# A two-layer gated model with attention and experts: the softmax of the 16 DCA keys placed later, unused products added, LayerNorm statistics placed in attention's loop

**Profile.** One profiled execution on the slowest core, in us unless ns is written; L12 is line 12 of the kernel. 1 busy time (PEld: TensorE's weight loads), 2 busy tenths in 40 slices (PEclk: granted clock), 3 DMA queues, 4 the chain that ended last, 5 costly groups with the idle time before them and its releaser, 6 DMA issues.

```text
span 2289.1 us, 35010 instructions
## 1 busy us (share of the span) xinstructions
PE 1862.4 (81%) x9819; PEld 1170.9 (51%) x9840; DVE 1605.4 (70%) x1950; ACT 1199.4 (52%) x2085; POOL 1125.7 (49%) x588
## 2 busy tenths in 40 slices
PE   3796897897896997995978998984888888888783
PEld 1343564343553433562434556433777777777673
DVE  7996466995567995557994556514877777877783
ACT  1553364552464453554543542004787787877783
POOL 5460261560351650551630540675777777776663
PEclk8798699898698898797988897997999999999997
DMA  5000000000000000000000005113676676776546
GB/s 209 0 0 1 10 1 1 0 0 1 10 1 1 1 0 12 1 1 1 0 0 1 1 1 202 38 51 89 153 164 127 155 170 143 158 154 151 123 52 109
DMA packets 52523, 131.37 MB, mean 57 GB/s; under 512 B 11258, under 2 KB 11706, under 8 KB 51270
## 3 DMA queue, kind: packets, MB, share of 16 engines
q0 software_dynamic: 32048, 62.79, 15.7%
q1 hardware_dynamic: 20374, 67.28, 8.7%
HBM read 203.33 MB, written 51.08 MB: 111 GB/s over the span
## 4 chain that ended last, share of the span: by engine, by line
PE 17%; issue 9%; DVE 7%; SPq 7%; POOL 4%; ACT 3%; DVEq 2%; DMA 2%; ACTq 1%; POOLq 0%
PE ps L1154 7%; POOL listd L535 4%; ACT wgup L757 2%; PE ps L1015 2%; DVE arena L1360 2%; DVE arena L1357 2%; DVEq L1651 1%; PE ps L988 1%; DMA region<-in_w_gu 1%; SPq L433 1%; SPq L424 1%; SPq L435 1%; SPq L425 1%; SPq L434 1%; SPq L426 1%
## 5 line engine op out<-in xcount | busy, mean ns | idle before, releaser
L523 POOL TENSOR_TENSOR arena<-arena,prob_scale 128x992 f32<-128x992 f32 x128 | 235.0, 1840 | 490.9 <-DVE prob_scale L1482 490.9
L517 POOL TENSOR_TENSOR arena<-arena,Cr 128x2048 f32<-128x2048 f32 (+1 forms) x60 | 263.3, 4389 | 302.0 <-DVE arena L1360 299.3
L555 POOL DMA_INDIRECT out<-region,meta x127 | 289.1, 2276 | 164.0 <-ACT region L789 114.5
L1652 DVE TENSOR_TENSOR wgup<-region,wgup 128x1536 fp32r<-128x1536 f32 x127 | 223.2, 1758 | 129.9 <-issue 97.3
L1154 PE MATMUL ps<-wgup,GTp 128*128 128x384 f32 x1524 | 307.1, 350 | 2.0 <-DVE GTp L1642 2.0
L1154 PE MATMUL ps<-wdnp,aTp 96*128 96x512 f32 x762 | 216.5, 421 | 109.7 <-DVE aTp L1666 109.6
L1154 PEld LDWEIGHTS ps<-wgup,GTp 128*128 128x128 f32 x1524 | 268.4, 194 | 4.3 <-DVE GTp L1642 2.7
L902 PE MATMUL ps<-arena,ident 128*128 128x512 f32 x512 | 241.1, 614 | 8.0 <-DVE arena L1374 6.3
L1469 DVE TENSOR_REDUCE nm<-ps 128x2 f32<-128x992 f32 x128 | 151.7, 1188 | 105.4 <-PE ps L988 105.3
L757 ACT ACTIVATE wgup<-region 128x1536 fp32r x127 | 189.4, 1491 | 68.0 <-issue 30.3
L547 POOL DMA_INDIRECT region<-Hd,meta x127 | 200.8, 1581 | 42.5 <-issue 38.4
(11 more groups left out here) (276 smaller groups left out, 3290.2 us busy)
## 6 DMA issues: line engine op xcount, KB each, us to landing
region<-in_w_gu SPq DMA_DIRECT2D x127, 768.0 KB
region<-in_w_dn SPq DMA_DIRECT2D x127, 384.0 KB
out<-region SPq DMA_DIRECT2D x1, 4352.0 KB, 15.5
Hd<-arena SPq DMA_DIRECT2D x16, 256.0 KB, 6.8
out<-X SPq DMA_DIRECT2D x16, 256.0 KB, 2.0
out<-out POOLq DMA_DIRECT2D x1, 4096.0 KB, 22.7
X<-in_x SPq DMA_DIRECT2D x1, 3072.0 KB
ctx<-in_ctxT SPq DMA_DIRECT2D x4, 512.0 KB, 3.6
```

Of the source, the lines that this page charges most:

```text
L517: pool.tensor_tensor(hs[n % 3][:, :e], hs[n % 3][:, :e], Cr[:, n % 2, :].unsqueeze(1).to_broadcast([P, e, L]), ALU.mult).then_inc(hc_ready ...
L523: pool.tensor_tensor(Pr[s][:, :, 0:MAIN], Pr[s][:, :, 0:MAIN], escale[:, s, :].unsqueeze(2).to_broadcast([P, 2, MAIN]), ALU.mult)\
L555: pool.indirect_dma_start((out, out2)[s % 2], bass.IndirectOffsetOnAxis(meta[:, s, 0:1].bitcast(U32), 0), Yb[:, s % 4], None, compute_op=A ...
L1652: dve.tensor_tensor(wgup[:, u % 2, 1], wgu[:, ds1(at)].rearrange("p a k f -> p (a k) f"), wgup[:, u % 2, 0], ALU.subtract).then_inc(wgu_lo, 1)
```

**Timings so far.**

| What | Before |
|---|---|
| Median of 3 runs (lowest to highest) | 2300.26 us (2295.04 to 2308.51) |
| The profiled execution: its time / its span | 2290.85 us / 2289.1 us |
| Busy share: PE, DVE, ACT, POOL | 81%, 70%, 52%, 49% |
| First batch's attention, entry (240 to 258 us): PE busy, granted clock | 15.03 of 18 us, 0.71 |
| Mean of one DVE maximum (L1469), one DVE copy (L1511) | 1188 ns, 671 ns |
| Mean of one ACT exponential (L706, two per step), one ACT copy (L721) | 671 ns, 597 ns |
| Mean of one POOL product (L523) | 1840 ns |

**Computes.**

```python
x = x + tanh(g_xattn[0]) * mamba_scan(ctx, z=layernorm(x))          # LN1
x = x + tanh(g_ffn[0])   * (ternary(layernorm(x)) @ w.T)            # LN2
x = x + tanh(g_xattn[1]) * cross_attention(layernorm(x), y=ctx)     # LN3
x = x + tanh(g_ffn[1])   * experts(layernorm(x))                    # LN4: 32 experts, 6 of them per token

def _L1_xattn_ref(x, y, ...):                # H = 16 heads of 32, DCA = 16
    y_dca, y_main = y[:, -DCA:, :], y[:, :-DCA, :]
    ...                                      # q, k, v and k_dca, v_dca by head, q and k normalised
    ctx = _attn(q, k, v)                     # softmax over 496 keys
    ctx_dca = _attn(q, k_dca, v_dca)         # softmax of its own over 16 keys
    return (ctx + DCA_WEIGHT * ctx_dca) @ Wo + bo

def _attn(q, k, v):
    p = softmax(einsum('bhqd,bhkd->bhqk', q, k) * SCALE)
    return einsum('bhqk,bhkd->bhqd', p, v)
```

**Change tried.**

1. The DCA softmax's parts stand at other steps of the loop: the maxima and the subtraction behind step 0's copy (before: ahead of the loop), the exponential in ACT's step 1, the sums in DVE's step 2 (before: 0), the division on POOL in step 3 (before: 1), the turning in step 4 (before: 2), just ahead of the first weighing.
2. The DCA scores come in two groups of two token tiles, one on each side of step 2's scores. Unused products are added: 7 behind the query rows' expansion, 4 ahead of the DCA groups; between DCA tiles there are 2 instead of 3.
3. The statistics of LN1 for the next batch (four `bn_stats` and the averages) are taken in steps 16 to 20 of attention's loop, not at the next batch's start. The statistics of LN4, one `bn_stats` per 128 tokens, are taken right behind the sum that ends those tokens, in a tile of their own (`st4`), not all at the batch's end.

```diff
--- before.py
+++ after.py
@@ -64,10 +64,11 @@
 
 HALF = 2
 FILLERS = 4
-DCA_TURN = 2
+DCA_MAX, DCA_SUM, DCA_TURN = 0, 2, 4
 RG = 32
 B_AT, C_AT = DR, RG + DR
 JOIN_AT = (15, 23)
+STATS_AT = (16, 17, 18, 20)
 FIRST_TASK = 2
 TASKS = 2 * LT + 1
 DENSE = 8
@@ -149,6 +150,7 @@
     aff = sb("aff", [P, 6])
     wsum = sb("wsum", [P, (KT + 2 * KC) * H])
     st6 = sb("st6", [P, LT, 6])
+    st4 = sb("st4", [P, LT, 6])
     mv = sb("mv", [P, LT, 2])
     std = sb("std", [P, LT])
     rstd = sb("rstd", [P, LT])
@@ -711,8 +713,6 @@
                     query_scaled(i)
                 exps(0)
                 exps(1)
-                act.wait_ge(sd_used.sem, sd_used.at(b, 1))
-                act.activation(Pd, Pd, ACT.Exp).then_inc(pd_exp.sem, 1)
                 exps(2)
                 for it in range(NIT):
                     act.wait_ge(t_ready.sem, t_ready.at(b, it + 1))
@@ -724,6 +724,9 @@
                         act.activation(PdT[:, 1], ps[:, 5, :], ACT.Copy).then_inc(pdT_a.sem, 1)
                     if it + 3 < NIT:
                         exps(it + 3)
+                    if it == DCA_MAX + 1:
+                        act.wait_ge(sd_used.sem, sd_used.at(b, 1))
+                        act.activation(Pd, Pd, ACT.Exp).then_inc(pd_exp.sem, 1)
                 if b + 1 < B:
                     mixer_in(b, KT)
 
@@ -974,6 +977,7 @@
                 dense(DENSE, 2)
                 pe.wait_ge(rrow_ready.sem, rrow_ready.at(b, 2))
                 rows_out(0, 4, sdr)
+                dense(7, 2)
 
                 def scores(it):
                     t, pair = divmod(it, H // 2)
@@ -989,17 +993,18 @@
                                       K[tile][rows, 0:MAIN], start=True, stop=True)
                     i.then_inc(s_ready.sem, 1)
 
-                def scores_dca():
+                def scores_dca(tokens):
                     pe.wait_ge(qk_final.sem, qk_final.at(b, 8))
                     pe.wait_ge(kbd_ready.sem, kbd_ready.at(b, 1))
-                    for t in range(LT):
+                    for t in tokens:
                         for tile in range(KT):
                             at = (t % 2) * H * DCA + tile * HPT * DCA
                             i = pe.matmul(ps[:, 6 + t // 2, at:at + HPT * DCA], Q[:, tile, t * P:(t + 1) * P],
                                           Kbd[:, tile], start=True, stop=True)
                         if t < LT - 1:
-                            dense(3, 4)
-                    i.then_inc(sd_ready.sem, 1)
+                            dense(2, 4)
+                        if t == LT - 1:
+                            i.then_inc(sd_ready.sem, 1)
 
                 def turn(it):
                     pe.wait_ge(p_final.sem, p_final.at(b, it + 1))
@@ -1050,8 +1055,11 @@
                 scores(0)
                 pe.wait_ge(vbd_ready.sem, vbd_ready.at(b, 1))
                 scores(1)
-                scores_dca()
+                pe.wait_ge(rb_used.sem, rb_used.at(b, 2 * KT))
+                dense(4, 4)
+                scores_dca((0, 1))
                 scores(2)
+                scores_dca((2, 3))
                 def heads_join(t):
                     pe.wait_ge(cT_sb.sem, cT_sb.at(b, t + 1))
                     for k in range(KT):
@@ -1302,15 +1310,16 @@
                 dve.scalar_tensor_tensor(out=X[:, b * LT + t, :], in0=ps[:, 6 + t % 2, :], scalar=tg[:, 2:3],
                                          in1=X[:, b * LT + t, :], op0=ALU.mult, op1=ALU.add).then_inc(o_added.sem, 1)
 
+            def out_stats(b, t):
+                dve.wait_ge(o_added.sem, o_added.at(b, t + 1))
+                return dve.bn_stats(st4[:, t, :], X[:, b * LT + t, :])
+
             def batch_end(b):
                 heads_added(b, 3)
-                dve.wait_ge(o_added.sem, o_added.at(b, LT))
-                for t in range(LT):
-                    i = dve.bn_stats(st6[:, t, :], X[:, b * LT + t, :])
-                o.mark(i)
+                o.mark(out_stats(b, 3))
                 o.wait()
                 for t in range(LT):
-                    i = dve.bn_aggr(mv4[:, b * LT + t, :], st6[:, t, :])
+                    i = dve.bn_aggr(mv4[:, b * LT + t, :], st4[:, t, :])
                 i.then_inc(batch_done.sem, 1)
 
             mixer_in(0, 0)
@@ -1329,7 +1338,8 @@
                 dve.memset(ps[:, 6:8, 0:1], 0.0).then_inc(dAp_zero.sem, 1)
                 dve.wait_ge(loaded, 16 * len(loads))
                 dve.wait_ge(batch_done.sem, batch_done.at(b, 0))
-                ln_stats(b, 0)
+                if b == 0:
+                    ln_stats(b, 0)
                 for e in range(KT):
                     dve.wait_ge(sp_ready.sem, sp_ready.at(b, e + 1))
                     i = dve.scalar_tensor_tensor(out=delta[:, e], in0=ps[:, e, :], scalar=vec("dt_b", e), in1=sp_ln[:, e],
@@ -1494,21 +1504,22 @@
 
                 maxima(0)
                 maxima(1)
-                maxima_dca()
                 over_sums(0)
+                over_sums(1)
                 maxima(2)
-                over_sums(1)
                 for it in range(NIT):
                     if it + 3 < NIT:
                         maxima(it + 3)
                     if it + 2 < NIT:
                         over_sums(it + 2)
-                    if it == 0:
+                    if it == DCA_SUM:
                         over_sums_dca()
                     dve.wait_ge(t_ready.sem, t_ready.at(b, it + 1))
                     if it >= 6:
                         dve.wait_ge(pv_done.sem, pv_done.at(b, (it - 6) // 2 + 1))
                     dve.tensor_copy(PT[:, it % 6, 0], ps[:, 4, :]).then_inc(pt_d.sem, 1)
+                    if it == DCA_MAX:
+                        maxima_dca()
                     if it == DCA_TURN:
                         dve.wait_ge(td_ready.sem, td_ready.at(b, 1))
                         dve.tensor_copy(PdT[:, 0], ps[:, 4, :]).then_inc(pdT_d.sem, 1)
@@ -1516,7 +1527,15 @@
                         heads_out(it // 8 - 1)
                     if it in JOIN_AT:
                         heads_added(b, JOIN_AT.index(it))
+                        out_stats(b, JOIN_AT.index(it))
+                    if b + 1 < B and it in STATS_AT:
+                        t = STATS_AT.index(it)
+                        i = dve.bn_stats(st6[:, t, :], X[:, (b + 1) * LT + t, :])
+                        if t == LT - 1:
+                            o.mark(i)
+                            ln_means(b + 1)
                 heads_added(b, 2)
+                out_stats(b, 2)
                 heads_out(LT - 1)
                 if b + 1 < B:
                     mixer_in(b, KT)
```

**Estimate beforehand.** It took TensorE's low clock and work order to bind attention's first 28 us, TensorE's full busyness afterwards, and DVE the batch's start; 2300 less 13.5 (statistics) and 27 (DCA softmax) gave about 2260 us, range 2234 to 2290.

**Outcome.** The edit cost 2.5% of the run time.

| | Before | After |
|---|---|---|
| Median (lowest to highest, 4 runs each) | 2303.26 us (2295.04 to 2308.51) | 2361.75 us (2350.91 to 2371.43) |
| Ratio, 95% interval | | 1.0253 (1.0215 to 1.0291) |
| Span of the profiled execution, granted clock over it | 2289.1 us, 0.898 | 2358.5 us, 0.869 |
| LN4 averages done, from the span's start | 1375.8 us | 1449.0 us |
| First batch: query reciprocal (DVE) to last `heads_out` | 239.2 to 370.4 = 131.2 us | 238.6 to 387.5 = 148.9 us |

The kernel became slower by 2.5%. The time came in attention. The windows of the first batch after the change answer to the earlier trace rows; the columns are the same: span, busy us and count of PE, PEld, DVE, ACT and POOL, granted clock, DMA share, GB/s.

The account below looks back on a forecast made before the run.

Parts of the forecast that it names:

- DVE no longer waits 9.46 us for the DCA scores, and the added products hold the clock through the entry: Attention's entry: DVE's 9.46 us idle goes, added products fill gaps; with clock at 1.00, step 0's turning at about 255.5.
- If the clock stays high, 11.8 us a batch, 47 us in all: Attention's loop: at clock 1.00, step 8's scores come near 273.5 instead of 285.22, gaining 11.8 us a batch, 47 in all.
- If it falls in the loop, about 6 us a batch stay: Attention's loop: if the clock falls there instead of at the entry, about 6 us a batch of gain remain.
- the 27 us that the sum took for the moved softmax: Attention, all batches: gain from the moved DCA softmax, weighed over the clock staying high, falling at entry or in loop.
- The slower case in the forecast, 2318 us: Attention steps 1 to 4: gappy work keeps the clock low some steps longer, about 1.8 us each; 2318 us, slower 0.04.
- The statistics are worth 13.5 us: Three batch starts, about 3.9 us each, and the last batch's end, 1.8 us: moved statistics save 13.5 us.

**Why the prediction was wrong.**

The cause. The change made the kernel 2.5% slower because TensorE's clock is at its lower level (granted 0.50, 1.2 GHz) from step 2 to step 15 of attention's loop in every batch, 71.7 us each, where it was low for 37.5 us in two batches before and for 27.3 us in the other two. With 21 unused products a batch put into TensorE's waits of steps 2, 3 and 4, and nothing taken away, the clock stayed at 1.00 in the loop and the kernel took 2249.5 us, against 2361.8 us for the change (on another chip), and 0.973 of the kernel before on its own chip. So the low level costs about 112 us (about 120 us by the ratios to the kernel before), more than the whole slowdown of 58 us. What brings it about is the place of the DCA softmax: with the added products taken out and the softmax at its new steps the kernel took 2392.7 us, with the softmax at its old steps 2271.7 us.

Step by step:

1. "DVE no longer waits 9.46 us for the DCA scores, and the added products hold the clock through the entry": right. The granted clock from 240 to 258 us went from 0.71 to 1.00, and step 0's turning started at 254.1 (forecast 255.5, before 262.75).
2. "If the clock stays high, 11.8 us a batch, 47 us in all": right in its mechanism and near in size (285.2 less 273.5 is 11.7). With the waits filled, step 8's scores started at 273.9 (forecast 273.5, before 285.2), and attention took 119.7 us a batch; before it took 131.2, 131.4, 128.4 and 128.7 us, which makes 40.9 us. The forecast took the gain of the first batch four times, and the last two batches had less low time to win back.
3. "If it falls in the loop, about 6 us a batch stay", and with it the 27 us that the sum took for the moved softmax: this is the step that failed. In place of a gain of 27 us attention took 76.2 us more. A gain of 6 us needs the level to rise soon after the fall, and no row was given for that. The level fell at the first long wait of the loop, 1.93 us ahead of step 2's turning. This wait is what the moved softmax made: DVE did the DCA maximum and subtraction (1.21 and 1.23 us), a maximum and a reciprocal before the copy that TensorE waited for. After it the level did not rise in the weighings of steps 4 to 14, in which TensorE had no idle time for 58 us. Two steps took 10.30 us there and 5.54 us at the higher level. From step 8's scores to the last context the loop took 111.0 us (276.5 to 387.5) where it took 85.2 us (285.2 to 370.4): 25.8 us lost, against 8.1 us won up to step 8's scores. That is the +17.7 us of the first batch.
4. The slower case in the forecast, 2318 us, named the right mechanism, "the clock stays low some steps longer", and gave it a chance of 0.04. It was mis-sized in both factors: eleven steps longer in each batch, where 2318 us stands for four to five, and 2.4 us for each of them (10.30 less 5.54 us, for two steps) instead of 1.8 us.
5. "The statistics are worth 13.5 us": right. Both traces give 3.9 us at each of three batch starts and 1.9 us at the end, 13.6 us. With the statistics alone moved the kernel took 0.983 (0.978 to 0.989) of the time before, a gain larger than these 13.6 us (0.6%); by the traces its span was 19.1 us shorter.

The Trainium skill, page "TensorE: Matmul & The Clock Gate", section "Terms", puts the penalty of a stretch at the half rate at half of its length. From step 8's scores on, the level was low for 55.7 us; by that rule it would have cost about 28 us, an estimate, and the rows gave 25.8 us. For the whole low stretch of 71.7 us the rule would give 36 us, and filling the waits gave back 29.2 us a batch (148.9 to 119.7 us).

The same page of the Trainium skill, section "HAM oscillation — how this bites in real kernels", describes waits for transfers inside a loop that put TensorE back to the lower rate in every pass. The traces here show such a fall once a batch, 0.2 to 0.3 us behind a wait of 1.93 us for a copy on DVE.

What stays open. Five unused bf16 products ahead of the first weighing, where TensorE waited 0.94 us, brought the level back eleven steps earlier, and the kernel took 2255.8 us. Whether they did it by filling the wait or by being another kind of work than the loop's transposes and 32-row products isn't told apart. Nor is it known why the kernel before rose behind its first weighing, at about 285 us, with no such product, or why, with the softmax at its old steps and the added products kept, the level rose behind the third, at about 302 us. That last kernel took 10 us more than the one without the added products (2282.1 against 2271.7 us), though its attention took 1.6 us less; the time came in the experts and the layers between, whose lines are the same. The 11.2 us lost in the stages between scan and attention came with rows at the lower level. These stages are low for as long, about 51 us a batch, in the kernel whose waits in the loop are filled, so the low level in attention doesn't bring them; no run was made for them.

**What to carry to other kernels.**

When work is moved from ahead of a loop into it, look for the longest single wait that it makes for TensorE, and then for what stands behind that wait: here 1.93 us of waiting was followed by 71.7 us at half speed, 58 of them without any idle time. Price a fall of the clock by how long the work behind it stays low, and do not take it for granted that the level rises where it rose in another order. Unused products were worth most in such a wait: 16 a batch in steps 2 and 3 were enough (2244.8 us), while those at the entry alone, with the old order, moved the fall of the first batch from 247 to 257 us and shortened four batches of attention by 1.6 us in all.

**What the runs showed of the hardware.**

TensorE busy without idle time for 58 us (274 to 332 us), on transposes of 128x128, products of 32 rows and products of 32 columns in float32, stayed at granted clock 0.50, and it was so in all four batches; the level rose within 0.6 us of the start of eight float32 products of 128x512 in step 15. The same loop entered at 1.00, with the waits filled, stayed at 1.00. But entering low doesn't fix the level until step 15: in the kernel before the same kind of loop was entered low and rose at about 285 us, and with the old softmax steps and the added products at about 302 us. So the same work was seen at either level with TensorE busy all the time, and the busy share alone doesn't tell which; what decides when the level rises isn't shown.

A wait of 1.93 us, after 18 us in which TensorE was busy for 17.55 us at 1.00, was followed by the fall in every batch. With unused products in the waits of steps 2 and 3, waits of 1.14, 0.83 and 0.94 us in steps 3 and 4 were not.
